# Two batches in each visit and four routings in one, in a TensorE-bound mixture kernel

**Profile.** One profiled execution on the slowest core, in us unless ns is written; L12 is line 12 of the kernel. 1 busy time (PEld: TensorE's weight loads), 2 busy tenths in 40 slices (PEclk: granted clock), 3 DMA queues, 4 the chain that ended last, 5 costly groups with the idle time before them and its releaser, 6 DMA issues.

```text
span 1376.0 us, 25115 instructions
## 1 busy us (share of the span) xinstructions
PE 1360.7 (99%) x10056; PEld 1098.0 (80%) x10056; DVE 874.4 (64%) x1434; ACT 432.0 (31%) x641; POOL 62.9 (5%) x126
## 2 busy tenths in 40 slices
PE   6999999999999999999999999999999999999999
PEld 5787787877877878778778888888888888888887
DVE  5882744626726537356179867776677776677764
ACT  4544324333343243233344312222122221222220
POOL 1201102002001010020000000000000000000000
PEclk9999999999999999999999999999999999999999
DMA  7424443243442334432456866666666665666651
GB/s 253 124 77 165 142 130 113 83 148 110 136 148 91 110 136 148 139 117 77 147 192 240 297 235 214 238 223 213 212 218 237 226 214 208 224 226 230 220 199 62
DMA packets 164467, 238.11 MB, mean 173 GB/s; under 512 B 11646, under 2 KB 128254, under 8 KB 162814
## 3 DMA queue, kind: packets, MB, share of 16 engines
q1 hardware_dynamic: 159902, 233.41, 49.5%
q0 software_dynamic: 3840, 1.97, 0.6%
q10 hardware_dynamic: 608, 1.11, 0.2%
HBM read 156.76 MB, written 77.59 MB: 170 GB/s over the span
## 4 chain that ended last, share of the span: by engine, by line
PE 97%; DVE 1%; DMA 1%; SPq 1%; issue 0%; ACT 0%
PE chain_a L1224 25%; PE bank_a L1199 25%; PE bank_bc L1199 19%; PE chain_c L1224 13%; PE chain_b L1224 6%; PE bank_bc L1145 4%; PE bank_bc L1159 4%; DVE w_f L821 1%; DMA w_f<-in_L_ffn_A 0%; DMA x_in<-in_x 0%; DVE w_f L778 0%; DVE w L842 0%; SPq L312 0%; DVE b_turned L811 0%; SPq L307 0%
## 5 line engine op out<-in xcount | busy, mean ns | idle before, releaser
L1224 PE MATMUL chain_a<-w,op 128*128 128x512 f32 x1536 | 363.9, 389 | 0.0
L1199 PE MATMUL bank_a<-slot,w 128*128 128x512 f32 x1536 | 360.6, 392 | 0.4 <-ACT w_f L600 0.4
L1224 PEld LDWEIGHTS chain_a<-w,op 128*128 128x128 f32 x1536 | 288.3, 188 | 59.9
L1199 PEld LDWEIGHTS bank_a<-slot,w 128*128 128x128 f32 x1536 | 285.8, 188 | 61.9 <-issue 1.4
L1199 PE MATMUL bank_bc<-slot,w 128*128 128x512 f32 x1152 | 266.1, 390 | 0.0
L1199 PEld LDWEIGHTS bank_bc<-slot,w 128*128 128x128 f32 x1152 | 215.6, 188 | 51.0 <-issue 6.5
L1224 PE MATMUL chain_c<-w,op 128*128 128x512 f32 x768 | 184.5, 389 | 0.0
L1224 PEld LDWEIGHTS chain_c<-w,op 128*128 128x128 f32 x768 | 144.1, 188 | 29.9
L974 DVE TENSOR_TENSOR io<-chain_a,io 128x512 f32<-128x512 f32 x128 | 88.2, 689 | 121.2 <-PE chain_a L1224 121.2
L688 ACT ACTIVATE op<-p 128x512 fp32r<-128x512 f32 x96 | 57.1, 626 | 294.0 <-DVE p L936 231.4
L785 DVE TENSOR_TENSOR slot<-b,slot 128x1024 fp32r<-128x1024 f32 x32 | 39.2, 1224 | 171.3 <-ACT slot L620 171.3
(11 more groups left out here) (61 smaller groups left out, 865.6 us busy)
## 6 DMA issues: line engine op xcount, KB each, us to landing
p<-h_dram SPq DMA_DIRECT2D x32, 1024.0 KB, 7.9
gt<-g_dram SPq DMA_DIRECT2D x256, 128.0 KB
io<-in_x SPq DMA_DIRECT2D x32, 1024.0 KB, 5.3
out<-io SPq DMA_DIRECT2D x31, 1024.0 KB, 3.9
x_in<-in_x SPq DMA_DIRECT2D x57, 512.0 KB, 4.4
h_dram<-out_t SPq DMA_DIRECT2D x96, 256.0 KB, 2.3
h_dram<-out_u SPq DMA_DIRECT2D x8, 1024.0 KB, 5.2
b_stage<-in_L_ffn_B SPq DMA_DIRECT2D x8, 512.0 KB, 4.3
```

The costliest lines, as they stand in the source:

```text
L1199: last = nc.tensor.matmul(up_bank(j, m), w7[j][:, a, c, m * P:(m + 1) * P], o[:, b, c % 2, :], start=(first and c == 0 and i == 0), stop=( ...
L1224: last = nc.tensor.matmul(chain_of(q, j), o[:, a, kt, :], w[:, b, kt, :], start=(first and kt == 0 and i == 0), stop=(kt == HK - 1 and i = ...
```

**Starting point.**

| what | before |
|---|---|
| median of 3 runs | 1377.25 us (1376.9 to 1377.38) |
| profiled execution: time, span | 1377.72 us, 1376.0 us |
| TensorE (PE) busy | 1360.7 us, 99% |
| chain that ended last: PE, of which batches (L1145) and routings (L1159) | 97%, of which 4% and 4% |
| VectorE (DVE), ScalarE (ACT) busy | 874.4 us (64%), 432.0 us (31%) |
| one combination on VectorE (L865) | 1.23 us |
| product j = 1 of the fourth round, behind the last routing | 327.50 to 338.51 us, 11.0 us |
| granted TensorE clock | 1.0 |

**Reference program.**

```python
W = weights[condition]
y = jnp.einsum('bct,bcd->bdt', x, W)              # conditioning
xf = y.reshape(-1, 1024)
scores = xf @ Wr.T                                # routing scores
top_vals, top_idx = jax.lax.top_k(scores, 16)
gates = jax.nn.softmax(top_vals, axis=-1)
G = jnp.zeros((N, K)).at[jnp.arange(N)[:, None], top_idx].set(gates)
h = jnp.einsum('nd,krd->nkr', xf, A)
out = x + 2.0 * jnp.einsum('nkr,kdr->nd', h * G[:, :, None], B)
```

**Modification.** From the second round on, batches with odd k write banks 2 and 3 of `bank_bc` and those with even k banks 0 and 1, so a batch waits for the eviction of the batch two before it. Each of the visits in j = 6 and the first one in j = 0 now holds two batches back to back. All four routings of the round stand in the last visit, after m = 3 of j = 0, and wait for the eviction of the round's last batch. On VectorE the low part of the last pair moves ahead of the combinations that wait for a routing. The first round stays as it was.

```diff
-        def y_bank(k):
-            return 2 if k == 1 else 0
+        def y_bank(r, k):
+            return 2 * (k % 2) if r > 0 or k == 1 else 0
...
                         for half in range(2):
                             up_combine(q, S1, half)
+                            if q > 0 and half == 0:
+                                batch_lo(q, 3)
                             up_combine(q, S3, half)
                             up_combine(q, S2, half)
-                            if half == 0:
+                            if q == 0 and half == 0:
                                 batch_lo(q, 3)
...
                 elif k > 1:
-                    pe.wait_ge(y_kept, n if k > 2 else n - 1)
+                    pe.wait_ge(y_kept, n if r == 0 and k > 2 else n - 1)
...
             def route(r, pair):
-                pe.wait_ge(y_kept, kept_at(r, 1, pair))
+                pe.wait_ge(y_kept, kept_at(r, 1, pair) if r == 0 else STEPS8 * (r + 1))
...
                         elif j == 0:
                             if m == 1:
                                 condition(q, 6)
-                                route(q, 2)
                                 condition(q, 7)
                             elif m == 3:
-                                route(q, 3)
+                                for pair in range(4):
+                                    route(q, pair)
...
                         if more and j == 6:
                             if m == 1:
                                 condition(q + 1, 2)
-                                route(q + 1, 0)
                                 condition(q + 1, 3)
                             elif m == 3:
                                 condition(q + 1, 4)
-                                route(q + 1, 1)
                                 condition(q + 1, 5)
```

More of the change, by code:

```diff
@@ L267, in batch_split, with conditioned @@
             return slot(PROD * r + pair // 2, pair % 2)
-        def y_bank(k):
-            return 2 if k == 1 else 0
-        def conditioned(k, i):
-            return bank_bc[:, y_bank(k):y_bank(k) + 2, i * TILES * C:(i + 1) * TILES * C
+        def y_bank(r, k):
+            return 2 * (k % 2) if r > 0 or k == 1 else 0
+        def conditioned(r, k, i):
+            return bank_bc[:, y_bank(r, k):y_bank(r, k) + 2, i * TILES * C:(i + 1) * TILES * C
                            ].rearrange("p h (t q) -> p t h q", t=TILES)
@@ L612, in keep @@
                 for i in range(2):
-                    last = nc.scalar.activation(by_item(y_block(*BATCH[r][k])[:, i, :]), conditioned(k, i), ACT.Copy)
+                    last = nc.scalar.activation(by_item(y_block(*BATCH[r][k])[:, i, :]), conditioned(r, k, i), ACT.Copy)
                 last.then_inc(y_kept, 1)
@@ L1144, in condition @@
                             rs, fs = slice(h * C, (h + 1) * C), slice(f * C, (f + 1) * C)
-                            last = nc.tensor.matmul(bank_bc[fs, y_bank(k) + h, (c * TILES + t) * C:(c * TILES + t + 1) * C],
+                            last = nc.tensor.matmul(bank_bc[fs, y_bank(r, k) + h, (c * TILES + t) * C:(c * TILES + t + 1) * C],
                                                     x_rows_at(r, k)[rs, t, c * P + f * C:c * P + (f + 1) * C],
```

**Estimate beforehand.** It took TensorE, busy for 99% of the span, as the bound. Savings and added routings summed to 0 to +1.5 us over seven rounds; it predicted 1378.0 us, 8 times in 10 between 1374.8 and 1380.5.

**Effect.** The edit hardly moved the run time (+0.15%).

The change makes no difference of weight: 1379.92 us against 1378.01 us (medians of 22 runs each), ratio 1.0015 with a 95% interval of 1.0010 to 1.0021. That is 1.9 us more.

What follows compares the result with a forecast made beforehand.

Steps and rivals of the forecast that it cites:

- The visits cancel: On TensorE each round, three visits of 3.75 us become 2.10, saving 4.95 us; three added routings cost 4.95 to 5.16 us.
- VectorE: Five combinations of 1.23 us now wait for routings; the 11.0 us product behind should keep TensorE from waiting.
- I expect no new wait: The combinations delayed on VectorE were to cause no new wait, as an 11.0 us product runs before their split is needed.
- The input's margin: A visit's second batch starts some 1.7 us earlier; its input, landing after 6.3 us, still leaves 1.2 us.
- strongest way to slower: Second-batch input loads land about 2 us later every round; TensorE waits about 1 us in each of seven, giving 1385 us.

**Why the prediction was right.**

It said 1378.0 us, no change within 0.2%, with 1374.8 to 1380.5 us as range. The measured 1379.92 us (1.0015) is inside, near the upper end. One of its steps failed, and that the range held in spite of it is owed to its width: the visits, the only term of the sum (0 to +1.5 us), came to about 0.03 us a round, some 0.2 us in all, and the rest of the 1.9 us is waiting that the sum had at nothing.

**The visits cancel: right.** Two batches back to back instead of batch, routing, batch were to save 1.65 us three times a round, and three more routings in the last visit to cost 1.65 to 1.72 us each. Measured without waits, the first visit fell from 3.74 to 2.03 us, and the last one rose from 1.88 us (325.62 to 327.50) to 7.03 us. Three visits save about 5.15 us, and 7.03 - 1.88 = 5.15 us come back. An undisturbed round takes 92.56 us where it took 92.53. The routing between two batches did hide the eviction, so there was nothing to win by taking it out.

**VectorE: right.** As forecast, the five combinations that now wait for the routings make TensorE wait nowhere. In the fourth round the product behind the routings starts at once (329.90 us) and runs 11 us without a gap, and the next product, for which the split made from the combinations was to be ready, follows it at once (340.95 us).

**"I expect no new wait": this step failed.** The main cause of the 1.9 us between the medians is new waiting of TensorE: in the profiled execution the changed kernel's visits hold 1.9 us of waiting for code and 0.4 us for inputs, 2.3 us in all, where those of the kernel before hold 0.7 us. It waits in the visit of j = 6 after m = 1, where the routing's 1.7 us between two batches had covered two deliveries that now come too late for the work: that of TensorE's own code and that of the second batch's input.

The code comes in blocks of 256 instructions, or 128 matmul records with their weight loads: 128 added transposes left the place of the wait as it was, and 28 and 34 moved it to another round, to the very record that a count from the kernel before gives. A product uses up a block in some 29 us, 128 matmuls of 0.227 us (10.88 us for 48, from start to start); two batches back to back use one up in 2 us. In one round of the profiled execution a block begins 5 product matmuls ahead of the two batches, so the next is wanted about 3 us later, while a burst of loads and stores fills the DMA engines. TensorE stood for 1.55 us there; before, it was 0.36 us. In both kernels the packet of code began 1.2 us after the start of that visit, and TensorE went on 2.4 us later; without the routing it was there to wait sooner. With eight matmuls put back between the two batches of that round, the wait went, and the round was not longer for them (94.35 against 94.43 us). With the 1 MB store and the gates' stores taken out of the burst, the packet of code came some 3 us earlier and the wait went too. The Trainium skill, on the page "Runtime: NRT & Kernel Launch", section "Instruction fetch mechanics", says that code is fetched in 16 KiB blocks of 256 instructions over the sequencer's own DMA queue, and that the cost of crossing a block's edge is mostly hidden. The trace agrees on the block (1.31 MB in 80 packets) and that most edges are hidden: from 60 us on, TensorE's timeline in the changed kernel lists idle time at one place alone, this one of 1.55 us.

The input's margin was worked out from the load of one round, 6.3 us of landing time, which left 1.2 us. That was the quickest of the seven rounds: in the kernel before the same load took up to 8.0 us, and in that round it landed half a us after the time at which the batch, without the routing, would have started. After the change it took up to 7.7 us, and there the batch waits 0.2 us. This is the mechanism that the prediction named as its strongest way to slower, in a few rounds instead of all seven, and with some tenths of a us instead of 1 us each; the longest, 0.98 us, came in the run with 34 added transposes.

With the code moved out of the way by 46 transposes and the 1 MB store put behind two inputs, no wait is left in the first visits, each is 2.02 or 2.03 us, and the time is 1378.54 against 1377.98 us (1.0006, 0.9997 to 1.0016). Each edit alone left it at 1.0015 and 1.0013 with overlapping intervals. So, by the medians, the two waits together carry most of what the change cost, 1.9 us with them and 0.6 us without; the interval of the kernel without them still overlaps that of the changed one. Their shares are not settled, and neither is the rest.

The sign of it stood in the trace of before. The second batch of that visit had two rounds, 3 and 8, in which it took 1.47 and 1.46 us instead of 1.11, by "issue". The prediction left them out. They were the visible end of a wait that the routing in front was hiding. And the loads of the seven rounds, read one by one, would have shown the input too late in round 7.

**What to carry to other kernels.**

Work that stands between two others may cover more than the wait that the code names; before it is taken out, look for small waits by "issue" or for data right behind it, since these say that the cover was just used up. A run of short matmuls uses code far faster than long ones do, so it is sensitive to DMA bursts just ahead of it, and to where its blocks of code happen to begin. Work out the margin of a load from its slowest landing over all rounds, not from one.

**What the runs showed of the hardware.**

From the start of a packet of code to the work that waited for it passed 2.25 to 2.5 us, however long TensorE had stood, in ten waits of eight kernels. It was 2.43 us in round 3 both before and after, 2.35 us in round 8 before, 2.39 and 2.46 us with 34 and 28 transposes, 2.28 us with 128 and 2.50 us with 46, 2.25 us with the stores late, and 2.42 and 2.28 us with one store moved. So the length of such a wait goes by when the packet passes and how soon the work gets there.

A wait may cost more than its length. In the kernel with only the store moved, TensorE stood 1.82 us in round 3, and the 24 product matmuls behind it took 7.35 us instead of 5.74. Timeline of TensorE, and windows of the same kernel (length, busy time of each engine, granted clock, DMA share, GB/s):

```profile
208.76 0.34 PE L1148 MATMUL bank_bc<-w_pair,x_in 64*64 64x64 f32 x6 [1.82 <-issue]
209.03 7.35 PE L1202 MATMUL bank_a<-slot,w 128*128 128x512 f32 x24
```

```profile
204.87:210.00 5.13, 3.31 (x133) 2.97 (x133) 1.23 (x1) 3.59 (x6) 0.00 (x0) 1.00 0.66 246
210.00:216.30 6.30, 6.30 (x21) 4.72 (x20) 0.00 (x0) 0.83 (x2) 0.00 (x0) 0.73 0.40 126
```

The granted clock was 1.00 up to 210 us and 0.73 in the mean of the 6.3 us behind it, so TensorE ran part of them at the lower of its two levels (1.2 and 2.4 GHz); what it had done before was to stand for 1.82 us. In the changed kernel, after 1.55 us, the clock from 209 to 215 us stayed at 1.00. Each is one execution, so that the wait brought the clock down is likely and not shown.

The place of a wait for code can be shifted from round to round by instructions that do no work, as the runs with transposes show. So a wait of 1 to 2 us can come or go through an edit far from the place that then waits.
